# A weight split moved within the first FFN, its steps alternated over the token tiles, copies and reciprocals reordered

**Profile.** One profiled execution on the slowest core, in us unless ns is written; L12 is line 12 of the kernel. 1 busy time (PEld: TensorE's weight loads), 2 busy tenths in 40 slices (PEclk: granted clock), 3 DMA queues, 4 the chain that ended last, 5 costly groups with the idle time before them and its releaser, 6 DMA issues.

```text
span 224.3 us, 3775 instructions; the slowest of 8 cores (221.3 to 224.3 us)
## 1 busy us (share of the span) xinstructions
PE 202.4 (90%) x1192; PEld 162.6 (72%) x1192; DVE 166.0 (74%) x487; ACT 147.5 (66%) x362; POOL 82.2 (37%) x68
## 2 busy tenths in 40 slices
PE   0899998989889997999997888989799999999994
PEld 0555875778658896988786567979699666778783
DVE  0965899656669546767877999589678679797953
ACT  3348885658649996644256866876777496769631
POOL 6110400860113993017517773488862000000000
PEclk9999999999999998899999999999999999999999
DMA  3799999301999200002006932516002599940000
GB/s 81 256 314 240 332 339 351 117 0 33 256 259 297 74 25 0 3 0 88 8 1 194 311 126 76 201 33 235 27 35 105 167 297 287 351 168 0 1 3 23
DMA packets 8996, 32.04 MB, mean 143 GB/s; under 512 B 2320, under 2 KB 2832, under 8 KB 8976
## 3 DMA queue, kind: packets, MB, share of 16 engines
q1 hardware_dynamic: 8976, 31.79, 44.5%
HBM read 31.66 MB, written 0.13 MB: 142 GB/s over the span
## 4 chain that ended last, share of the span: by engine, by line
PE 55%; DVE 22%; ACT 10%; issue 6%; POOL 4%; DMA 2%; SPq 0%; ACTq 0%; DVEq 0%
PE banks L675 24%; PE banks L738 5%; PE banks L896 5%; DVE w_raw_r L1104 5%; PE banks L679 4%; ACT w_hi L429 3%; PE banks L879 3%; DVE work L1348 3%; PE banks L680 3%; POOL w_raw_r L353 3%; PE banks L683 2%; PE banks L755 2%; DVE work L1424 2%; PE banks L763 2%; PE banks L972 2%
## 5 line engine op out<-in xcount | busy, mean ns | idle before, releaser
L353 POOL TENSOR_TENSOR w_raw_r<-w_raw,w_hi 128x1024 fp32r<-128x1024 f32 (+2 forms) x18 | 38.4, 2152 | 14.5 <-ACT w_hi L429 14.5
L429 ACT ACTIVATE w_hi<-w_raw 128x768 fp32r<-128x768 f32 (+3 forms) x48 | 40.2, 877 | 0.0
L1104 DVE TENSOR_TENSOR w_raw_r<-w_raw,w_hi 128x768 fp32r<-128x768 f32 (+1 forms) x30 | 30.0, 1034 | 1.3 <-ACT w_hi L429 1.2
L489 ACT ACTIVATE silu_out<-banks,st 128x256 f32<-128x256 f32 (+1 forms) x33 | 15.5, 471 | 20.9 <-PE banks L675 14.6
L675 PE MATMUL banks<-work_r 128*128 128x256 f32 (+1 forms) x144 | 27.8, 332 | 1.6 <-issue 0.7
L418 ACT ACTIVATE work_r<-banks 128x512 fp32r<-128x512 f32 x35 | 20.3, 594 | 13.5 <-PE banks L972 5.7
L1348 DVE CUSTOM_DVE_ANT_0 work<-banks,tables 128x256 f32<-128x256 f32 (+1 forms) x64 | 21.9, 384 | 9.1 <-PE banks L680 5.5
L346 POOL TENSOR_TENSOR st<-st,neg_half 128x1 f32<-128x1 f32 x16 | 8.8, 550 | 47.7 <-DVE st L1066 47.7
L675 PEld LDWEIGHTS banks<-work_r 128*128 128x128 f32 x144 | 21.3, 189 | 5.2 <-issue 1.4
L1213 DVE SCALAR_TENSOR_TENSOR hidden<-silu_out,wexp,banks 128x128 f32<-128x128 f32 x48 | 14.4, 342 | 8.4 <-ACT silu_out L489 6.8
L615 ACT ACTIVATE work<-work 128x256 f32<-128x256 f32 x32 | 15.9, 500 | 7.1 <-DVE work L1348 7.0
(11 more groups left out here) (220 smaller groups left out, 538.7 us busy)
## 6 DMA issues: line engine op xcount, KB each, us to landing
w_raw<-in_weights SPq DMA_DIRECT2D x18, 768.0 KB, 7.6
w_raw<-in_weights SPq DMA_DIRECT2D x20, 512.0 KB, 7.2
work<-in_weights SPq DMA_DIRECT2D x6, 768.0 KB, 14.6
w_raw<-in_weights SPq DMA_DIRECT2D x2, 384.0 KB, 15.3
tables<-in_tables SPq DMA_DIRECT2D x1, 576.0 KB, 17.2
on_all<-in_on_all SPq DMA_DIRECT2D x1, 404.0 KB, 16.2
x<-in_x SPq DMA_DIRECT2D x1, 256.0 KB, 4.2
work<-in_ctx SPq DMA_DIRECT2D x1, 128.0 KB, 2.2
```

Source lines behind the costliest of these rows:

```text
L353: ins = pool.tensor_tensor(part(j, 1)[:, c], raw_chunk(j)[:, c], f32(part(j, 0))[:, c], ALU.subtract)
L429: ins = act.activation(part(j, 0)[:, c], raw_chunk(j)[:, c], ACT.Copy)
L489: act.activation(silu_out[:, i % 2, 0:ne, :], bank(i % 2, 0, ne * P).rearrange("p (e c) -> p e c", e=ne), func, scale=row_scale(t)).then_i ...
L1104: ins = dve.tensor_tensor(part(j, 1)[:, c], raw_chunk(j)[:, c], f32(part(j, 0))[:, c], ALU.subtract)
```

**Timings so far.**

- time, median of 3: 226.76 us
- the profiled execution's own time: 226.07 us
- its span on the slowest core: 224.3 us
- PE busy: 202.4 us (90%)
- DVE busy: 166.0 us (74%)
- ACT busy: 147.5 us (66%)
- POOL busy: 82.2 us (37%)

**Task.**

```python
def _L0_ffn_ref(hidden_states, ...):            # H 256, I 1024, MI 128, 8 experts, top 2
    dense_in = _rms(hidden_states, rn_pre1)
    dense_out = _gelu_tanh(dense_in @ w_gate) * (dense_in @ w_up) @ w_down
    dense_out = _rms(dense_out, rn_post1)
    ...
    router_logits = xr @ router_w
    probs = jax.nn.softmax(router_logits, axis=-1)
    top_w, top_i = jax.lax.top_k(probs, K)
    ...
    eo = jnp.einsum('tem,emh->teh', _gelu_tanh(g) * u, we_down)
    moe_out = _rms(jnp.einsum('te,teh->th', aff, eo), rn_post2)
    return _rms(dense_out + moe_out, rn_post)

def _L1_xattn_ref(q, latent_kv, Wq, Wkv_expand, Wout):   # 16 heads of 16
    qp = q @ Wq.T
    k, v = jnp.split(latent_kv @ Wkv_expand.T, 2, axis=-1)
    ...
    attn = jax.nn.softmax(jnp.where(causal, scores, lowest), axis=-1)
    return (attn @ v) @ Wout.T

x = x + jnp.tanh(g_xattn[0]) * _L0_xattn_ref(ctx_512, _layernorm(x), ...)
x = x + jnp.tanh(g_ffn[0]) * _L0_ffn_ref(_layernorm(x), ...)
x = x + jnp.tanh(g_xattn[1]) * _L1_xattn_ref(_layernorm(x), ctx_512, ...)
x = x + jnp.tanh(g_ffn[1]) * _L1_ffn_ref(_layernorm(x), ...)
```

**Patch.** Four things move. The chunk dense1, which was plain, is split: half of the high part ahead of the rows of the other tile, half behind them, and its low part on VectorE ahead of the first step; dense3 becomes plain instead. The first three dense chunks are each done for both tiles in turn (before, the own tile's first two steps came first), so the other tile's rows are transposed inside the first step. On ScalarE the copies of the context products come ahead of the step's weight split, and the copies of the head values behind the squares. In the cross attention the reciprocals of the own tile are formed at the slot's begin, ahead of the masks, with the factor folded into the widening.

```diff
--- before.py
+++ after.py
@@ -61,7 +61,7 @@
 LATE = [CHUNK[f"moe1_{_i}"] for _i in range(9, 15)]
 LATE_RING = 6 * FFN_CHUNK
 PLAIN_OUT = 3
-WHOLE = [CHUNK[k] for k in ("dense0", "dense1", "moe1_2", "moe1_4", "moe1_7", "moe1_11")] + \
+WHOLE = [CHUNK[k] for k in ("dense0", "dense3", "moe1_2", "moe1_4", "moe1_7", "moe1_11")] + \
         [CHUNK[f"o{_i}"] for _i in range(PLAIN_OUT)]
 HI = [1 + sum(i not in WHOLE for i in range(j)) for j in range(len(SIZES))]
 def ring_places(chunks, size_of_ring):
@@ -99,18 +99,17 @@
 for _j in range(len(SIZES)):
     _sem = "whole" if _j in WHOLE else "lo_pool" if _j in LO_POOL else "lo_dve"
     LO.append((_sem, 1 + sum(sem == _sem for sem, _ in LO)))
-F0_SPLITS = {2: "dense2", 3: "dense3", 4: "moe0_0", 5: "moe0_1", 6: "moe0_2", 7: "moe0_3", 8: "xkv",
+F0_SPLITS = {2: "dense2", 4: "moe0_0", 5: "moe0_1", 6: "moe0_2", 7: "moe0_3", 8: "xkv",
              9: "xq", 10: "xo"}
 X_SPLITS = {2: "k", 3: "v", 4: "q0", 5: "q1", 6: "q2", 7: "q3"}
 S_SPLITS = {1: "q6", 4: "q7", 6: "o3", 8: "o4", 9: "o5", 10: "o6", 11: "o7", 13: "shared"}
 F1_SPLITS = {1: "moe1_3", 2: "moe1_5", 3: "moe1_6", 5: "moe1_8", 6: "moe1_9", 7: "moe1_10", 9: "moe1_12", 10: "moe1_13",
              11: "moe1_14", 12: "moe1_15"}
-SPLIT_LATE = ["moe1_0", "moe1_1"]
+SPLIT_LATE = ["dense1", "moe1_0", "moe1_1"]
 IN_TURN = 3
 F0_CHUNKS = [f"dense{_i}" for _i in range(I0 // (2 * P))] + [f"moe0_{_i}" for _i in range(E0 // 2)]
 DENSE_CHUNKS = I0 // (2 * P)
-F0_ORDER = [(c, t) for t in (OWN, 1 - OWN) for c in range(IN_TURN - 1)] + \
-           [(IN_TURN - 1, t) for t in (OWN, 1 - OWN)] + \
+F0_ORDER = [(c, t) for c in range(IN_TURN) for t in (OWN, 1 - OWN)] + \
            [(c, t) for t in (OWN, 1 - OWN) for c in range(IN_TURN, len(F0_CHUNKS))]
 DENSE_LAST = {t: F0_ORDER.index((DENSE_CHUNKS - 1, t)) for t in range(T)}
 MOE0_FIRST = F0_ORDER.index((DENSE_CHUNKS, OWN))
@@ -457,6 +456,10 @@
             act.wait_ge(s["tr_norm"], 1)
             act.wait_ge(s["cols_loaded"], 16)
             gained_whole(bank(6), GAIN_PRE1, S, tokens(OWN))
+            split_hi("dense1", (0,))
+            act.wait_ge(s["tr_norm"], 2)
+            gained_whole(bank(6), GAIN_PRE1, S, tokens(1 - OWN))
+            split_hi("dense1", (1,))
             act.wait_ge(s["rstd_ready"], RSTD_FIRST + 1)
             def head_values():
                 act.wait_ge(s["xzero"], 1)
@@ -471,7 +474,7 @@
                 act.wait_ge(s["xkv_mm"], i + 1)
                 dst = xk[0][:, 2 * i:2 * i + 2, :] if i < MTX // 2 else xv
                 copy(dst, bank(7).rearrange("p (m c) -> p m c", m=2), s["xkv_hi"])
-            def ffn(ph, func, ahead, row_scale, extra=None, before=None):
+            def ffn(ph, func, ahead, row_scale, extra=None, before=None, between=None):
                 steps = FFN[ph]
                 def hid_hi(i):
                     ne = steps[i][1]
@@ -492,6 +495,8 @@
                         before(i)
                     if i:
                         hid_hi(i - 1)
+                    if between:
+                        between(i)
                     split_hi(ahead.get(i), (0, 1))
                     if extra:
                         extra(i)
@@ -501,10 +506,7 @@
                 hid_hi(len(steps) - 1)
             def rows_of_moe0_first(i):
                 if i == 0:
-                    act.wait_ge(s["tr_norm"], 2)
-                    gained_whole(bank(6), GAIN_PRE1, S, tokens(1 - OWN))
                     act.wait_ge(s["rstd_ready"], RSTD_FIRST + 2)
-                if i == 1:
                     gained_hi(xt_a, bank(6), GAIN_PRE1)
                 if i == F0_STEPS - 1:
                     rows_of_cross(OWN)
@@ -520,10 +522,6 @@
                 if i == ROUTER_AT:
                     act.wait_ge(s["logits"], 1)
                     gained_hi(xt_b, bank(6), GAIN_PRE2)
-                if 0 <= i - XKV_AT < XKV_ROUNDS:
-                    context_hi(i - XKV_AT)
-                if i == XKV_AT + 3:
-                    head_values()
                 for t in range(T):
                     if i == DENSE_LAST[t] + 3:
                         act.wait_ge(s["f0_dn"], DENSE_LAST[t] + 1)
@@ -532,6 +530,11 @@
                     mixture_square(OWN)
                 if i == MOE0_LAST[OWN] + 3:
                     sum_square(OWN)
+                if i == XKV_AT + 3:
+                    head_values()
+            def context_beside_moe0(i):
+                if 0 <= i - XKV_AT < XKV_ROUNDS:
+                    context_hi(i - XKV_AT)
             def mixture_square(t):
                 act.wait_ge(s["f0_dn"], MOE0_LAST[t] + 1)
                 square(bank(MOE0_BANK[t], 0, H), 4, t)
@@ -555,7 +558,7 @@
             def values_hi():
                 act.wait_ge(s["xo_n"], T)
                 copy(xo_t[:, :, tokens(1 - OWN)], xo.rearrange("p (m c) -> p m c", m=MTX), s["xohi"], half_sign)
-            ffn("f0", ACT.Gelu_apprx_tanh, F0_SPLITS, lambda t: st[:, 1, t:t + 1], rows_of_moe0, rows_of_moe0_first)
+            ffn("f0", ACT.Gelu_apprx_tanh, F0_SPLITS, lambda t: st[:, 1, t:t + 1], rows_of_moe0, rows_of_moe0_first, context_beside_moe0)
             queries_turned(OWN)
             mixture_square(1 - OWN)
             for slot in range(X_SLOTS):
@@ -737,6 +740,9 @@
                             pe.wait_ge(s["xt_whole"], rows_ready + k + 1)
                             last = pe.matmul(bank(i % 2, 0, w), xt_whole[:, k, c], raw_chunk(j)[:, k * w:(k + 1) * w],
                                              start=k == 0, stop=k == KT - 1, skip_group_check=True)
+                            if ph == "f0" and i == k == 0:
+                                pe.wait_ge(s["xt_whole"], KT)
+                                rows_of_dense(1 - OWN)
                             continue
                         last = product3(bank(i % 2, 0, w), lambda l: rows_at[l][:, k, c],
                                         lambda r: part(j, r, k * w, (k + 1) * w), start=k == 0, stop=k == KT - 1)
@@ -778,8 +784,8 @@
                     if i >= 2:
                         down(i - 2)
             def rows_of_f0(i):
-                if i in (2 * T, MOE0_FIRST):
-                    pe.wait_ge(s["xt_lo"], XT_MOE0 if i > 2 * T else XT_DENSE)
+                if i in (T, MOE0_FIRST):
+                    pe.wait_ge(s["xt_lo"], XT_MOE0 if i > T else XT_DENSE)
                 return (xt_b if FFN["f0"][i][4] else xt_a), S
             def sums_of_f0(i):
                 _, _, t, _, weighted = FFN["f0"][i]
@@ -821,9 +827,6 @@
                                        lambda w: part(CHUNK["xkv"], w, MTX * P, MTX * P + H))
                 last.then_inc(s["xkv_mm"], 1)
             def beside_f0(i):
-                if i == 0:
-                    pe.wait_ge(s["xt_whole"], KT)
-                    rows_of_dense(1 - OWN)
                 if i == ROUTER_AT:
                     pe.wait_ge(s["router_lo"], 2)
                     pe.wait_ge(s["xt_lo"], XT_ROUTER)
@@ -1261,8 +1264,9 @@
                 dve.tensor_tensor(lo, bank(7).rearrange("p (m c) -> p m c", m=2), f32(hi), ALU.subtract)\
                     .then_inc(s["xkv_lo"], 1)
             def beside_f0(i):
+                if i == 0:
+                    gained_lo(xt_a, bank(6), GAIN_PRE1, 0)
                 if i == 1:
-                    gained_lo(xt_a, bank(6), GAIN_PRE1, 0)
                     dve.wait_ge(s["router_hi"], 2)
                     for hi_lo, src in ((router0, raw_router0), (router1, raw_router1)):
                         dve.tensor_tensor(hi_lo[1][:, :, :], src[:, :, :], f32(hi_lo[0][:, :, :]), ALU.subtract)\
@@ -1305,6 +1309,7 @@
                 c, t = F0_ORDER[i]
                 column = 2 * (c - DENSE_CHUNKS) + e
                 return wexp0[:, t, column:column + 1]
+            split_lo("dense1", (0, 1))
             ffn("f0", {i: name for i, name in F0_SPLITS.items() if name != "dense2"}, weight0, beside_f0, ahead_of_f0)
             ask_square(3, 1 - OWN, EPS0)
             def queries_lo(t):
@@ -1313,11 +1318,11 @@
                 dve.scalar_tensor_tensor(xq_rows[:, :, 1, :], bank(X_QUERIES[t], 0, H).rearrange("p (h d) -> p h d", h=NHX),
                                          st[:, 0, t:t + 1], f32(xq_rows[:, :, 0, :]), ALU.mult, ALU.subtract)\
                     .then_inc(s["xq_lo"], 1)
-            def reciprocals_wide(t):
+            def cross_reciprocals(t):
                 dve.wait_ge(s["xex"], X_EXPS[(X_OWN if t == OWN else len(X_UNITS)) - 1])
-                step(dve.tensor_scalar(xrec[:, t, :], xsum[:, t, :], HDX ** -0.5, None, ALU.mult))
-                step(dve.reciprocal(xrec[:, t, :], xrec[:, t, :]))
-                dve.tensor_copy(xrec_wide, xrec[:, t, :].rearrange("p (h o) -> p h o", o=1).to_broadcast([P, NHX, 2 * HDX]))\
+                step(dve.reciprocal(xrec[:, t, :], xsum[:, t, :]))
+                dve.tensor_scalar(xrec_wide, xrec[:, t, :].rearrange("p (h o) -> p h o", o=1).to_broadcast([P, NHX, 2 * HDX]),
```

(7 more changed lines are left out.)

**Effect.** New time over old: 0.9845, so faster.

The changed kernel takes 223.39 us (median of 4 runs, 223.33 to 223.66), against 226.77 us before in the same set (226.45 to 227.62). The ratio is 0.9845, 95% interval 0.9801 to 0.9888. The profiled execution took 223.34 us, its span on the slowest core 221.6 us; before, these were 226.07 and 224.3 us.

A forecast was written before the change was run, and what follows sets the result against it. TensorE was taken as the limit where the change acts, with late feeders opening gaps. Terms of 1.1 + 0.6 + 0.7 + 1.1 = 3.5 us, less 0.5, left 3.0 us: 223.8 us predicted, range 221.9 to 225.9.

The forecast's parts named there:

- 1.1 us in the weight splits of the first FFN: First FFN: moving the split from dense3 to dense1 gains 1.9 us against 0.8 us of new waiting, net 1.1 us.
- 0.6 and 0.7 us from ScalarE's new order: ScalarE: context copies ahead of a weight split remove the 0.63 us wait; head values behind the square save 0.7 us.
- 1.1 us from the reciprocals of the cross attention: Cross attention: TensorE waits 1.3 us for widened reciprocals behind VectorE's masks; formed ahead of them, they save 1.1 us.
- less 0.5 us: Taken off the 3.5 us sum for waits that merely move, leaving 3.0 us.
- The early delay: First FFN: half of dense1's pair precedes the first gelu and the third step needs low rows behind it; 0.8 us new waiting.
- The gain was put at 1.9 us: First FFN: TensorE's gaps of 0.46 and 0.76 us before two expert steps, plus 0.7 us of VectorE's backlog behind them.

**Why the time was right and the reasons were not.**

The forecast was 223.8 us (221.9 to 225.9) and the time is 223.39 us. It was put together from 1.1 us in the weight splits of the first FFN, 0.6 and 0.7 us from ScalarE's new order, and 1.1 us from the reciprocals of the cross attention, less 0.5 us. Only the last of these reached the end. What filled the gap is a term that the forecast did not have, half the clock behind a wait, so that the sum came out right is luck.

**The main cause: the reciprocals, and the clock behind them.** Before, TensorE stood still for 1.29 us until VectorE had the widened reciprocals of the own tile, and on four of eight cores it was then granted half its clock, 1.2 instead of 2.4 GHz, for about 3.4 us. Those cores ended at 223.7 to 224.3 us, the others at 221.3 to 222.4 us, and the slowest core sets the time. With the new reciprocals alone, and nothing of the FFN changed, the kernel takes 223.49 us (ratio 0.9835, 0.9747 to 0.9924), as fast as the whole change. With everything but the reciprocals changed it takes 227.47 us, ratio 0.9982 (0.9939 to 1.0025).

**That the clock has a share of its own** is shown by four matmuls without use put into that wait: nothing behind it starts sooner, but the clock holds, and the kernel takes 225.18 us, 1% less than before on the same chip (ratio 0.9899, 0.9809 to 0.9989). There the new reciprocals alone gave 1.65%, so by an estimate from the two ratios about 1.0% is the clock and the rest the wait itself. The forecast had all numbers of the wait and put the clock at nothing; it did not compare the cores, where a mean clock of 0.992 stood beside four spans that were 2 us longer. The page "TensorE: Matmul & The Clock Gate" of the Trainium skill, Part 1, says that the gate grants half or all of the clock by how busy TensorE has been lately, and that the same program may meet it differently from run to run. The traces agree: behind the wait the granted clock was 0.5 on core 0 of before and 1.0 in its other stretches, and the fall came on one to seven of the eight cores in the comparable runs of before.

**Why the wait was long.** The forecast named the masks that stood ahead of the reciprocals and took the move ahead of them to be the cure. That step was right in the lesser part and missed the greater one, an instruction held beside GpSimd. The trace of before, core 0, has the small multiply for the reciprocals, 16 elements a row, the reciprocal and the widening copy behind it, and GpSimd:

```profile
84.76 1.08 DVE L1318 TENSOR_SCALAR work<-work 128x16 f32<-128x16 f32 x1
85.87 0.25 DVE L1319 RECIPROCAL work<-work 128x16 f32<-128x16 f32 x1
86.16 0.43 DVE L1320 COPY work<-work 128x512 f32<-128x512 f32 x1
```

```profile
71.82 13.99 POOL L353 TENSOR_TENSOR w_raw_r<-w_raw,w_hi 128x1024 fp32r<-128x1024 f32 x6
```

The other tile's multiply of the same size takes 0.17 us at a time when GpSimd is idle. GpSimd subtracted weights without a break from 71.82 to 85.81 us, and the multiply, of 1.08 us, ended at 85.84 us. Moved ahead of the masks in its old form, the group is held as well: the widening copy takes 2.24 us instead of 0.43, and the kernel takes 226.95 us, not to be told from before (0.9961, 0.991 to 1.0012). Left behind the masks in the new form it takes 224.11 us, with a wait of 0.44 us and no fall of the clock; these 0.44 us are what the place behind the masks costs. The new form has no instruction that stands still beside GpSimd; its widening takes 0.69 us, more than the free copy, and that is cheap. The place may add some tenths: in three comparable runs the new form alone has a median of 223.82 us, and in four the new form in the new place 223.49 us. The page "SBUF — State Buffer" of the Trainium skill, section "Who interferes with whom", says that VectorE's copies and multiplies by a scalar between places in SBUF can contend with GpSimd for a shared pair of ports, which the one that issues first holds for its whole instruction, and excepts the multiply that also writes out its accumulator. The trace agrees with both: 2.24 us for the copy, 0.69 us for the form with the accumulator, both while GpSimd was busy.

**The weight split moved in the FFN: expected 1.1 us gained, measured none.** Both terms were mis-sized.
- The early delay was put at 0.8 us and is 1.2 us (dense2's step starts at 25.73 us, before at 24.54 us). The other tile's transposes, the hidden rows and the low rows each opened a gap, 0.34, 0.26 and 0.35 us, and the split of dense2 moved late with them.
- The gain was put at 1.9 us: TensorE's gaps of 0.46 and 0.76 us, and 0.7 us of work that VectorE was behind. That counts one delay more than once. Before, VectorE worked without a break up to the hidden rows of the sixth step, the low half of dense3 among that work, and the gelu that these rows need had ended at 29.17 us. After, VectorE was idle when the gelu came, 1.0 us later. The gelu and the hidden rows, before and then after:

```profile
28.70 0.47 ACT L489 ACTIVATE silu_out<-banks,st 128x256 f32<-128x256 f32 x1
29.08 0.87 DVE L1092 SCALAR_TENSOR_TENSOR xt_b_lo<-banks,tables,xt_b_hi 128x256 fp32r<-128x256 f32 x2
29.87 0.47 DVE L1220 SCALAR_TENSOR_TENSOR hidden<-silu_out,st,banks 128x256 f32<-128x256 f32 x1
```

```profile
29.73 0.48 ACT L492 ACTIVATE silu_out<-banks,st 128x256 f32<-128x256 f32 x1
30.24 0.48 DVE L1223 SCALAR_TENSOR_TENSOR hidden<-silu_out,st,banks 128x256 f32<-128x256 f32 x1 [0.23 <-ACT silu_out L492]
```

So the 0.7 us that VectorE was behind were there, and they went; the 1.0 us by which the gelu comes later took more. Behind this point VectorE has the same row of things in both kernels: hidden rows, the low half of the first expert chunk, router weights, hidden rows, the next low half. It lasts 6.6 us both times, so TensorE's wait at its end is 0.77 us instead of 0.76, and comes 0.4 us later. By an estimate from these rows the move could bring 0.7 us there at most, against an early delay of 1.2 us.

**A new wait of 1.52 us.** The low half of the last expert chunk is formed by two instructions of VectorE, and beside them GpSimd forms one half of the context weights. The instructions of VectorE on that line after, 36 to 45 us, and GpSimd's:

```profile
L1107 DVE TENSOR_TENSOR w_raw_r<-w_raw,w_hi x5: 949/950/2591, 35.9 to 40.8; 128x768 fp32r<-128x768 f32 x5
```

```profile
40.27 2.35 POOL L352 TENSOR_TENSOR w_raw_r<-w_raw,w_hi 128x768 fp32r<-128x768 f32 x1 [10.30 <-ACT w_hi L428]
```

The last one of VectorE, begun at 40.8 us, takes 2.59 us where the others take 0.95. The same two engines before:

```profile
39.84 1.81 DVE L1104 TENSOR_TENSOR w_raw_r<-w_raw,w_hi 128x768 fp32r<-128x768 f32 x2
```

```profile
39.88 3.49 POOL L353 TENSOR_TENSOR w_raw_r<-w_raw,w_hi 128x768 fp32r<-128x768 f32 x1 [11.48 <-ACT w_hi L429]
```

There both of VectorE's ran through, and GpSimd's took 3.49 us, at a place where nobody waited; with VectorE away the same instruction takes 1.85 us. The section "Who interferes with whom" of the page "SBUF — State Buffer" of the Trainium skill says that two such subtractions, both reading SBUF, contend for the shared pair, and that the order of issue decides who is held. The traces agree that one of the two is held while the other runs. Which one it is does not come out of the recorded starts: GpSimd's stands ahead of VectorE's second instruction in both kernels, and only in the changed kernel did it go first; why is not shown. With GpSimd held back until VectorE is done, VectorE's two instructions take 1.82 us together and the changed kernel 222.42 us instead of 223.39.

**ScalarE's order: as expected, and used up.** The waits of 0.63 us (context) and 0.88 us (centred rows) went. They paid back most of what the collision and the early delay had cost; the last expert chunk's step starts 1.78 us late and the own queries 0.2 us late. So the forecast of these two terms, 0.6 and 0.7 us, held and their gain did not reach the end. The 0.5 us taken off for waits that merely move was far too little: for the FFN 1.1 + 0.6 + 0.7 = 2.4 us were forecast, and up to 0.6 us were lost instead, 0.2 us on the slowest cores. For the reciprocals 1.1 us were forecast, and with the clock they brought all of the 3.4 us.

**What to carry to other kernels.**

Look at every core's span and clock before explaining the slowest one: where equal work ends at two different times, find the wait in front of the half clock, and price the wait together with what follows it. When a small VectorE instruction takes several times as long as its twin, see what GpSimd was doing; another form of the same arithmetic may cure what another place does not. And before a piece of work is taken out of a crowded engine, look how long the input of its next work has lain ready: the move buys that much at most, and the waits that follow from it must not be added to it.

**What the runs showed of the hardware.**

- A wait of 1.29 us of TensorE was followed by half the clock on some cores and not on others with the same program; waits of 0.44 and 0.66 us at the same place were not followed by it in the comparable runs, one of 0.8 us was, on one or two cores a run. Falls came in sizes: a mean clock of 0.992 with about 2 us more of span, 0.984 with about 4 us, and 0.977 with about 5 us.
- A VectorE copy of 512 elements a row took 2.24 us instead of 0.43 and a multiply of 16 elements 1.08 instead of 0.17 while GpSimd subtracted; the reciprocal took 0.25 us with and without it, and the widening with an accumulator 0.69 us with and without it.
- Of two subtractions of VectorE and GpSimd that overlap, one is held: VectorE's took 2.59 instead of 0.95 us in one kernel, GpSimd's 3.49 instead of 1.85 us in the other.
